# The low part of the transposed first residual: VectorE from PSUM, or GpSimd from SBUF

### What is the reference?

```python
# x: (8, 128, 512), eight sequences; every residual is scaled by tanh of a gate
x = x + tanh(g_xattn[0]) * autocorrelation(layernorm(x), ctx, ctx)
x = x + tanh(g_ffn[0])   * L0_ffn(layernorm(x), c1_w, c2_w, w1, w2t)
x = x + tanh(g_xattn[1]) * L1_xattn(layernorm(x), ctx, ...)
x = x + tanh(g_ffn[1])   * L1_ffn(layernorm(x), up, down, perm)

def L0_ffn(xf):                                # xf: the normalised FIRST RESIDUAL
    inter = xf @ c1_w.T @ c2_w.T               # 512 -> 16 -> 1792
    idx = argmax of each block of 32 in inter
    h = relu(xf . w1[idx])                     # as xf @ w1.T, masked
    return h @ w2t[idx]
```

### What was edited?

From the third step on (t >= 2), `x1T_lo` is computed by GpSimd. Its operand is `x1n` in SBUF, which holds ScalarE's f32 copy, in place of PSUM bank 4. The call stands in GpSimd's list behind the inverse root of the first normalisation and ahead of the others, inside the step. In the second step (t = 1) VectorE still does it. `second_normalise`, which overwrites `x1n`, now waits for the whole of `b_xT` of the sequence before.

```diff
@@ gpsimd
+            def transposed_low(s):
+                pool.wait_ge(*b_xT.upto(s, 2))
+                pool.tensor_tensor(x1T_lo[:].rearrange("p c t -> p (c t)"), x1n,
+                                   x1T_hi[:].rearrange("p c t -> p (c t)").bitcast(F32), ALU.subtract)\
+                    .then_inc(b_xT.sem, 1)
+
@@ gpsimd, step
                 if c:
+                    transposed_low(t - 1)
                     inverse_root(3, d_ln, d_rstd, t - 2)
                 if 0 < t < NB:
                     inverse_root(1, b_ln, b_rstd, t)
@@ vector
             def second_normalise(s, par):
                 dve.wait_ge(*b_rp.upto(s - 1))
+                dve.wait_ge(*b_xT.upto(s - 1))
                 normalise(1, x1n, x1[par], b_rstd, b_xn, s)
@@ vector, step
                 if b:
                     gate_low(sb_)
-                if b:
+                if t == 1:
                     transposed_low(sb_)
                 if a and t != 1:
                     first_normalise(sa, par)
```

### What did one profiled run look like?

How to read it: one execution, slowest core, us unless ns; L and a number is a source line. 1 busy time by engine, 2 the same in 40 slices (tenths; PEclk the granted TensorE clock), 3 DMA queues, 4 the chain that set the end, 5 groups by cost and what they waited for, 6 DMA issues and landing times.

```text
span 423.9 us, 7343 instructions
## 1 busy us (share of the span) xinstructions
PE 389.0 (92%) x2647; PEld 279.0 (66%) x2647; DVE 324.9 (77%) x728; ACT 211.5 (50%) x589; POOL 74.9 (18%) x99
## 2 busy tenths in 40 slices
PE   6887889999999999999999999999999899989872
PEld 3335666787678776877687678767886687655441
DVE  2857895899789978997899879987998686644511
ACT  5646511656175617471738164816571436486431
POOL 1276644100110011001100110011000310100243
PEclk9999999999999999999999999999999999999997
DMA  8865400020002001200110011101000580011251
GB/s 290 298 199 193 124 2 25 2 75 2 25 26 77 1 16 35 76 1 2 49 67 10 0 51 32 46 0 51 4 24 15 153 328 4 25 27 39 87 175 49
DMA packets 19107, 28.65 MB, mean 68 GB/s; under 512 B 1664, under 2 KB 10880, under 8 KB 19072
## 3 DMA queue, kind: packets, MB, share of 16 engines
q1 hardware_dynamic: 9552, 17.50, 12.1%
q0 software_dynamic: 1552, 6.42, 4.4%
q10 hardware_dynamic: 7968, 4.26, 3.5%
HBM read 22.02 MB, written 6.29 MB: 67 GB/s over the span
## 4 chain that ended last, share of the span: by engine, by line
PE 44%; DVE 34%; ACT 12%; issue 8%; POOL 1%; ACTq 0%; DVEq 0%; POOLq 0%
PE bank L834 9%; PE bank L718 7%; PE bank L781 6%; PE bank L814 5%; DVE ffn L1213 3%; PE bank L776 3%; ACT probs_all L590 3%; DVE eq L1198 2%; DVE kmax L1203 2%; PE bank L740 2%; DVE eq L1205 2%; DVE work L1129 2%; DVE bmax L1196 2%; PE bank L936 2%; DVE work L1141 2%
## 5 line engine op out<-in xcount | busy, mean ns | idle before, releaser
L590 ACT ACTIVATE probs_all<-bank,nsmax 128x128 f32<-128x128 f32 x128 | 45.3, 386 | 27.0 <-DVE nsmax L1234 27.0
L425 POOL TENSOR_TENSOR vare<-mv,eps 128x1 f32<-128x1 f32 x32 | 7.3, 229 | 288.3 <-DVE mv L1118 288.3
L553 ACT ACTIVATE hT_hi<-bank 128x512 fp32r<-128x512 f32 (+1 forms) x32 | 17.4, 545 | 75.3 <-PE bank L718 75.3
L834 PE MATMUL bank<-w_hi,hT_hi 128*128 128x512 f32 x112 | 35.6, 433 | 0.8 <-ACT hT_hi L553 0.6
L814 PE MATMUL bank<-w_hi,x1T_hi 128*128 128x512 f32 (+1 forms) x128 | 34.6, 392 | 0.3 <-DVE x1T_lo L1266 0.3
L834 PE MATMUL bank<-w_hi,hT_lo 128*128 128x512 f32 x112 | 31.4, 396 | 0.0
L814 PE MATMUL bank<-w_hi,x1T_lo 128*128 128x512 f32 (+1 forms) x128 | 31.3, 366 | 0.0
L834 PE MATMUL bank<-w_lo,hT_hi 128*128 128x512 f32 x112 | 31.3, 395 | 0.0
L814 PE MATMUL bank<-w_lo,x1T_hi 128*128 128x512 f32 (+1 forms) x128 | 31.2, 365 | 0.0
L781 PE MATMUL bank<-work,inv 128*128 128x512 f32 x64 | 28.9, 594 | 0.5 <-DVE work L1167 0.5
L590 ACT ACTIVATION_READ_ACCUMULATOR probs_all<-bank,nsmax 128x1 f32 x128 | 28.9, 225 | 0.0
(11 more groups left out here) (155 smaller groups left out, 866.7 us busy)
## 6 DMA issues: line engine op xcount, KB each, us to landing
probs_all<-in_w SPq DMA_DIRECT2D x8, 512.0 KB, 3.8
scratch<-probs_all ACTq DMA_DIRECT2D x14, 256.0 KB, 2.3
ctx_in<-in_ctx SPq DMA_DIRECT2D x8, 256.0 KB, 3.2
x_and_x<-in_x SPq DMA_DIRECT2D x8, 256.0 KB, 3.4
q_and_va<-in_ctx_t SPq DMA_DIRECT2D x8, 256.0 KB, 2.6
x_and_x2n<-in_w SPq DMA_DIRECT2D x3, 512.0 KB, 5.7
q_and_va<-in_w SPq DMA_DIRECT2D x3, 512.0 KB, 3.6
probs_all<-in_c2r SPq DMA_DIRECT2D x2, 448.0 KB, 7.0
```

Of the source, the lines that this page charges most:

```text
L553: act.activation(hT_hi[:, 0:n], bank[4][:, 0:n], ACT.Copy).then_inc(b_hT.sem, 1)
L590: e = act.activation(pr[:, k % 2, r, :], score_bank(k, s)[:, r * P:(r + 1) * P], ACT.Exp, bias=nsmax[:, r, k:k + 1], accum_out=sums[:, r, ...
L834: m = pe.matmul(bank[7][:], x[:, k * P:(k + 1) * P], w[:, k0 // P + k, :], start=q == 0 and j == 0, stop=q == nq - 1 and j == len(passes) - 1)
```

### What were the times without the change?

| | before |
|---|---|
| median time, us | 426.83 |
| the profiled execution's own time, us | 425.76 |
| its span, us | 423.9 |
| PE busy, us (share) | 389.0 (92%) |
| DVE (VectorE) busy, us (share) | 324.9 (77%) |
| ACT (ScalarE) busy, us (share) | 211.5 (50%) |
| POOL (GpSimd) busy, us (share) | 74.9 (18%) |
| mean granted TensorE clock | 0.994 |
| chain that ended last | PE 44%, DVE 34%, ACT 12%, issue 8%, POOL 1% |

### Faster or slower?

Slower: a run takes 1.5% more time than it did.

The changed kernel took 432.75 us (median of 4 runs, 431.96 to 433.12) against 426.87 us for the kernel before; the ratio is 1.0147, with a 95% interval of 1.0126 to 1.0168. It is 5.9 us slower.

The account below looks back on a forecast made before the run. The prediction took the fronts of steps t = 2 to 7 and of the last step to decide the time: 426.8 - 0.2 (middle steps' gain) + 4.7 (TensorE's last-step stall) = 431.3 us, between 429.7 and 432.6 us.

Parts of the forecast that it names:

- The subtraction can start only when the last gather has ended, and TensorE stands still for 4.7 us.: Last step: GpSimd's four gathers end at 341.12 us, its subtraction at about 342.5; in-order TensorE waits about 4.7 us at `hidden`.
- The chain runs through TensorE almost without a gap, so nothing absorbs this.: Last step: waits run through TensorE almost without a gap for 16 us, so the 4.7 us stall counts in full.
- The sum, 426.8 - 0.2 + 4.7 = 431.3 us, and its upper bound of 432.6: Whole kernel: 426.8 us, less 0.2 gained in middle steps, plus the last step's 4.7 stall; range 429.7 to 432.6.
- A gain of 0 to 0.1 us a step, some 0.2 us over six: Steps t = 2 to 7: VectorE drops 0.69 us but waits for ScalarE's latents copies, so little is gained.
- GpSimd takes 1.2, perhaps 1.3 us, and delivers in time in the middle steps.: Steps t = 2 to 7: GpSimd's subtraction ends near 163.5 us, before the first `hidden` matmul at 164.37 us.
- The way out that was named: Strongest way to not slower: middle steps give back 4.1 us, later last-step waits absorb 1 us; about 426.4 us.

### Why was the prediction right in direction and missed its range?

The main cause of the measured outcome: in the last step GpSimd's list has four gathers ahead of the subtraction, so TensorE stood still for 4.7 us in front of the hidden products, in a stretch where it sets the end; and its clock, which fell to half in that idle time, took 1.8 us more. With the subtraction put ahead of the gathers the kernel took 427.39 us in place of 432.75 (before: 426.87, and 425.93 beside that run).

- **"The subtraction can start only when the last gather has ended, and TensorE stands still for 4.7 us."** Right in mechanism and size. The trace shows a wait of 4.70 us for GpSimd, and the first hidden matmul 4.77 us later than before. With only two gathers ahead of the subtraction the wait was 2.24 us.
- **"The chain runs through TensorE almost without a gap, so nothing absorbs this."** Right: from the end of those hidden products to the last scatter the two traces take 78.95 and 78.96 us.
- **The sum, 426.8 - 0.2 + 4.7 = 431.3 us, and its upper bound of 432.6.** This is the step that failed: the sum had no term for what the idle time does to TensorE's clock. The granted clock went from 1.00 to 0.50 at about 339.4 us, 1.9 us into the stand-still, and the hidden products behind it took 4.68 in place of 2.90 us: a missing term of 1.78 us, more than the 0.15 us by which the median passed the bound. (The profiled execution, 431.96 us, carries this term too and still lies below 432.6.) With 18 unused matmuls put into the idle time the clock stayed at 1.00 and the twelve matmuls took 2.88 us; the whole kernel then still took 432.27 us, as its clock fell in the tail instead. The Trainium skill has the rule (TensorE: Matmul & The Clock Gate, Part 1): 2.4 GHz is granted to a busy array and 1.2 GHz to an idle one. In the last step of the changed kernel the trace agrees: the clock went to 0.50 in the idle time and back to 1.00 after 4.0 us of work, and these are the only levels held for longer there.
- **"A gain of 0 to 0.1 us a step, some 0.2 us over six", because ScalarE's copies of the latents hold VectorE in the middle steps.** Nearly right; the gain was zero. From t = 2 to t = 8 the traces take 260.33 us before and 260.34 after. ScalarE's copies did hold VectorE, which was idle for 0.37 us until they ended. But that was half of the reason. With one of ScalarE's context copies, which stand ahead of them in its list, left out, the six steps got shorter by 0.49 us, and by the same 0.49 us with the subtraction on GpSimd as well: TensorE's query coefficients end at the same place. The prediction named one limit of two.
- **"GpSimd takes 1.2, perhaps 1.3 us, and delivers in time in the middle steps."** Right: 1.27 us, ending at 163.09 us, ahead of the hidden products.
- **Left out altogether: GpSimd slows VectorE while it subtracts.** The normalise `xn`, 0.54 us before, took 1.19 us in t = 2 and 0.76 us in t = 3 to 7 of the changed kernel, and one subtraction of `keys_low`, 0.28 us before, took 2.03 us in t = 8. That is 3.5 us more, and most of the reason why VectorE's busy time fell by 0.4 us only with 4.8 us of work taken away. It cost nothing in the changed kernel, since VectorE had slack there. It did cost about 0.9 us where the subtraction ran ahead of the gathers, because it then met the normalise of the second residual, which lasted 1.49 in place of 0.55 us and which TensorE waits for. With the subtraction off GpSimd in the last step, that normalise took 0.55 us again. The Trainium skill names such a contention in GPSIMD Engine Reference, section 1 (Specifications): the SBUF interfaces are shared with VectorE, with contention for VectorE instructions that have two SBUF inputs or run in a two-port mode. The trace agrees for `keys_low`, which has both inputs in SBUF, and for the two subtractions that make the low part of `r_s`: they have one input in PSUM, ran beside GpSimd's subtraction (161.99 to 162.58 us in t = 4) and kept their 0.59 us. The normalise has one tensor input; that it ran in a two-port mode is shown by no run.
- **The way out that was named** (the middle steps give back 4.1 us, and waits later in the last step take up 1 us of the stall) did not happen: nothing took up the stall, and with the subtraction on GpSimd in the middle steps alone the kernel took 426.54 us against 425.88 (ratio 0.9995 to 1.0036).

What stays open: the median of the changed kernel is 0.8 us above the execution that was profiled (432.75 and 431.96 us), with a mean clock of 0.980 in two of its other runs against 0.986. Another fall of the clock in the tail, as the run with the added matmuls shows (1.6 us there), would fit, but those runs have no trace here. Why the clock fell in that tail is open as well.

### What carries over to other kernels?

Before a piece of work moves to another engine, walk through that engine's list in every step, the first and the last above all: the free engine of the middle steps may be the busy one in the drain, and an engine that works in order hands its whole delay on. When a wait on TensorE is added, price its clock as well as its length, and when a term looks small, look whether another engine ends at the same place before counting on it. And after a large loss is mended, compare again: here the new place of the subtraction brought a loss of 0.9 us of its own.

### What did the runs show of the hardware that was not expected?

- The cost of a fallen clock need not grow with the wait. After a stand-still of 4.7 us the hidden products lost 1.78 us; after one of 2.24 us the clock fell too, at 338.75 us, and they lost 2.36 us and the matmuls behind them 0.4. In both traces it stayed at 0.50 for 6.8 us (339.4 to 346.2 and 338.75 to 345.6 us), of which TensorE worked for 4.0 us and for 6.1 us: what counts is how much work falls into that stretch. The Trainium skill calls the moment at which the clock comes up after a start run-variable (TensorE: Matmul & The Clock Gate, Part 1). The moment at which it fell was not fixed here either: 1.9 and 1.5 us after the last matmul, in one execution of each of two kernels.
- The clock can be kept up in one place and lost in another: with the added matmuls it stayed at 1.00 through the last step, then fell in the tail at 419.3 us, when TensorE, after an idle time of 1.43 us, had been working for 1.2 us, with some two dozen small matmuls left, and 1.6 us went there.
- GpSimd does not merely slow a VectorE instruction that needs the shared interfaces; the instruction seems to be held to the end. The normalise started at 335.06 us and ended at 336.55, 0.3 us after GpSimd's subtraction (334.99 to 336.26); `xn` in t = 4 ended at 163.38 us, again 0.3 us after it (163.09). With two gathers ahead of the subtraction it was a bf16 product with two SBUF inputs (`key`): 1.90 in place of 0.42 us, ending at 339.65 us, 0.3 us after the subtraction (339.36).
